# One opening in another order: keys' weights at the head of the queue, rows of scales and POOL's fills moved back, a split taken over by VectorE

## The chip, the cores and the metric

The kernel runs on one core of one Trainium2 chip. It uses TensorE (PE), VectorE (DVE), ScalarE (ACT), GpSimd (POOL) and SyncE (SP), which issues most transfers. The metric is the device time of one execution in microseconds (us); the time given for a kernel is the median of its runs. Each engine works through its own list in the order in which the code writes it, and waits at semaphores for the others.

## What is computed

A gated cross-attention block and a feed-forward block with a dynamic mask, each added to x. Cut to what matters:

```python
# x: (2, 1024, 256), ctx: (2, 77, 256), 16 heads of 64
xn = layer_norm(_layernorm(x), ln_in_g, ln_in_b)
cn = layer_norm(ctx, ln_ctx_g, ln_ctx_b)
q = xn @ Wq
k, v = split(cn @ Wkv)                     # Wkv: (256, 2048)
k, v = concat(k, null_k), concat(v, null_v)   # 78 keys
q = l2_normalize(q) * q_scale
k = l2_normalize(k) * k_scale
attn = softmax(q @ k.T * 8)
x = x + tanh(g_xattn) * layer_norm((attn @ v) @ Wo, ln_out_g, ln_out_b)
xc = _layernorm(x)
# up to 3 steps of relu(xc @ Wm.T) * active @ Wp.T; a mask of the
# 1024 chosen of 3072 columns decides whether a later step counts
x = x + tanh(g_ffn) * ffn(xc)
```

## The kernel before

x is held as 16 tiles of 128 tokens by 256 (`resid`, four loads of four tiles), and turned (transposed) in 8 chunks of two tiles. To keep float32 accuracy with the fast matmul format, operands are split into a high half (a rounded copy, on ACT) and a low half (the rest, a subtraction on VectorE or POOL); a product is then three matmuls (`three`, L1453 to L1455).

The opening, whose order the change touches:

- SP's queue (L482 to L504): context `cx`, three rows of scales (`rows` 4 to 6: q_scale, k_scale, the null value), the first 512 columns of the keys' weights (`Wkv_s`), the first four tiles of x, the other 512 columns, `wq_raw`, the values' weights, more of x, and so on.
- ACT's queue: four rows of the layer norms' gains (L661), then the two gates (L662, L663), each spread over 128 partitions. POOL issues the null key.
- The context is normalised (VectorE `context_norm`, L1048; ACT L699), turned by TensorE (`context_turn`), scaled into `cT`. Ahead of and behind these TensorE runs dummy turns (`keep_busy`, L1709). `turn_parameters` (L1508) turns all seven rows of parameters in PSUM bank 7; VectorE's `parameters` (L1035, L1036) copies them and forms the product of the scales, `qk`.
- TensorE then makes the keys (L1524, 16 instructions: two per product), turns two chunks of x (`turn_x`, L1473; the second goes into bank 7 and waits for `qk_ready`), makes the values (L1538) and begins with the queries (L1453 to L1455, 12 matmuls per tile).
- ACT copies the keys out (L715), guesses the inverse root for x's norm (L674, L677; VectorE refines the guess), writes the normalised tiles `z` (L694), and makes the high halves of Wq (`wq_high`, L710) and x (`xn_high`, L766).
- VectorE scales each turned chunk into `xf` (`xn_whole`, L1108) and makes the low halves of Wq (L1274); it sums the squares of the keys (L1213) and scales them (L1226). POOL makes the low halves of x (`xn_low`, L561) and fills `KB` (L553) and `VB` (L556, L599) with zeros, which the keys' and values' copies are put into.

The attention steps t = 1 to 15 work on tile t's scores while the probabilities of tile t-1 are turned and multiplied: scores (PE), scaled into `E` by VectorE (L1141), exponentials (ACT), their sum and reciprocal (L1148, L1150), POOL normalises `E` (L567), TensorE turns it, ACT and VectorE split it into `ph` (L830) and `pl` (L1192), TensorE multiplies with the values (L1616, L1618). In steps 1, 3 and 5 a further chunk of x is turned and split too (`TURN`); in steps 1, 6 and 9 the query norms of four tiles are made (`NORMS`; L1121 the maximum, L781 and L784 ACT's guess, L1128 to L1130 its refinement). In step 1 the queries of tile 8 stand in two halves around the accumulation; the second half waits for `xf` of chunk 5.

Every order is written out by hand; nothing is planned by a program.

## Time and profile before

| | |
|---|---|
| median of 3 runs | 333.2 us (333.09 to 333.3) |
| the profiled execution | 333.65 us, its span 331.9 us |
| PE busy | 321.3 us, 97% of the span |
| DVE, ACT, POOL busy | 68%, 50%, 37% |
| the chain that ended last | PE 83%, DVE 10%, DMA 2%, ACT 2% |
| HBM read, written | 11.58 MB, 2.10 MB |

The page gives each engine's busy share and the chain of work that ended last, followed back from the last instruction. The timeline gives each instruction (or a run of equal ones) with its start, its length and, in brackets, how long the engine had been idle ahead of it and what ended that. An engine that is idle while another one sets the end costs nothing; so the idle times of TensorE, which is busy nearly all the time, are the ones to read first, and then whoever ends them.

### The profile page before, as it was taken

What the parts mean: (1) busy time and instruction counts of PE and PEld (TensorE: products, weight loads), DVE (VectorE), ACT (ScalarE), POOL (GpSimd) and SP (SyncE); (2) the same over time, 40 slices, a digit from 0 to 9 for tenths busy, and PEclk for the clock granted to TensorE, in tenths of its full rate; (3) what the DMA queues carried; (4) which work ended last, traced back from release to release, by engine and by line L of the source; (5) the groups of instructions that cost most, each with busy time, mean ns of one, the idle gap of its engine ahead of it and who ended that gap; (6) DMA issues with size and microseconds to landing.
All of it is one profiled execution on the core that took longest, in us unless ns stands there. A gap on an engine that the chain in (4) does not pass through costs nothing.

```text
span 331.9 us, 5047 instructions
## 1 busy us (share of the span) xinstructions
PE 321.3 (97%) x1886; PEld 284.8 (86%) x1886; DVE 224.2 (68%) x511; ACT 164.5 (50%) x339; POOL 121.2 (37%) x122
## 2 busy tenths in 40 slices
PE   7889999999899999999999999999999999999995
PEld 6278898789789888989888889998889998889994
DVE  4389986456676878887778865568576675543680
ACT  3489864475354465464665544235455425542411
POOL 4353011006314632966244752350531522830121
PEclk9999999999999999999999999999999999999998
DMA  3993000070000000000000000000000019100011
GB/s 108 395 342 111 1 2 0 0 253 1 0 2 0 1 2 0 3 1 0 2 0 3 0 0 2 0 2 0 0 3 1 2 47 235 35 0 2 0 65 67
DMA packets 10275, 14.02 MB, mean 42 GB/s; under 512 B 1259, under 2 KB 8841, under 8 KB 10121
## 3 DMA queue, kind: packets, MB, share of 16 engines
q1 hardware_dynamic: 9889, 13.66, 12.7%
q8 instruction: 16, 0.26, 0.3%
q14 instruction: 10, 0.08, 0.1%
q10 hardware_dynamic: 296, 0.01, 0.0%
q0 software_dynamic: 64, 0.01, 0.0%
HBM read 11.58 MB, written 2.10 MB: 41 GB/s over the span
## 4 chain that ended last, share of the span: by engine, by line
PE 83%; DVE 10%; DMA 2%; ACT 2%; SPq 1%; issue 1%; POOL 0%; POOLq 0%; DVEq 0%; ACTq 0%
PE ps L1453 18%; PE ps L1455 17%; PE ps L1454 17%; PE ps L1616 10%; PE ps L1618 5%; PE ps L1638 5%; PE ps L1587 3%; DMA Wkv_s<-in_L_xattn_Wkv_dram 2%; PE ps L1569 2%; PE ps L1524 2%; DVE small L1090 1%; PE ps L1653 1%; DVE small L1113 1%; DVE kn L1226 1%; DVE Wql L1274 1%; PE ps L1473 1%
## 5 line engine op out<-in xcount | busy, mean ns | idle before, releaser
L567 POOL TENSOR_TENSOR E<-E,small 128x1248 f32<-128x1248 f32 x16 | 36.4, 2275 | 83.8 <-DVE small L1150 83.8
L1616 PE MATMUL ps<-VW,ph 128*128 128x512 f32 x160 | 58.7, 403 | 0.0
L830 ACT ACTIVATE ph<-ps 128x512 fp32r<-128x512 f32 (+1 forms) x48 | 23.5, 526 | 60.8 <-PE ps L1638 60.8
L1618 PE MATMUL ps<-VW,pl 128*128 128x256 f32 x160 | 44.9, 281 | 0.0
L1192 DVE TENSOR_TENSOR pl<-ps,ph 128x512 fp32r<-128x512 f32 (+1 forms) x48 | 27.4, 599 | 20.6 <-ACT ph L830 20.6
L1616 PEld LDWEIGHTS ps<-VW,ph 128*128 128x128 f32 x160 | 30.1, 188 | 6.9 <-issue 0.2
L1453 PE MATMUL ps<-Ah,xnh 128*128 128x390 f32 (+1 forms) x96 | 33.9, 353 | 0.0
L1454 PE MATMUL ps<-Al,xnh 128*128 128x390 f32 (+1 forms) x96 | 33.8, 352 | 0.0
L1455 PE MATMUL ps<-Ah,xnl 128*128 128x390 f32 (+1 forms) x96 | 33.8, 352 | 0.0
L1141 DVE TENSOR_TENSOR E<-ps,small 128x390 f32<-128x390 f32 (+1 forms) x48 | 27.2, 587 | 7.2 <-PE ps L1455 6.4
L561 POOL TENSOR_TENSOR xnl<-xf,xnh 128x512 fp32r<-128x512 f32 x8 | 11.2, 1394 | 54.8 <-ACT xnh L766 54.8
L1618 PEld LDWEIGHTS ps<-VW,pl 128*128 128x128 f32 x160 | 30.3, 189 | 0.3
L1453 PE MATMUL ps<-Wqh,xnh 128*128 128x512 f32 x64 | 26.8, 419 | 2.2 <-DVE xf L1108 1.3
L1453 PE MATMUL ps<-Wph,hh_a 128*128 128x256 f32 x96 | 27.7, 289 | 0.0
L1454 PE MATMUL ps<-Wpl,hh_a 128*128 128x256 f32 x96 | 27.1, 283 | 0.0
L1455 PE MATMUL ps<-Wph,hl_a 128*128 128x256 f32 x96 | 27.1, 283 | 0.0
L1245 DVE SCALAR_TENSOR_TENSOR hl_a<-ps,hh_a 128x512 fp32r<-128x512 f32 x24 | 16.4, 682 | 14.3 <-ACT hh_a L853 14.3
L1455 PE MATMUL ps<-Wqh,xnl 128*128 128x512 f32 x64 | 25.2, 393 | 0.0
L1454 PE MATMUL ps<-Wql,xnh 128*128 128x512 f32 x64 | 25.1, 391 | 0.0
L1148 DVE TENSOR_REDUCE small<-E 128x16 f32<-128x1248 f32 x16 | 23.1, 1446 | 0.4 <-ACT E L797 0.4
L853 ACT ACTIVATE hh_a<-ps 128x512 fp32r<-128x512 f32 x24 | 14.3, 598 | 17.7 <-PE ps L1455 17.7
L1638 PE MATMUL ps<-ident,E 128*128 128x128 f32 x160 | 22.7, 272 | 0.0
(204 smaller groups left out, 793.9 us busy)
## 6 DMA issues: line engine op xcount, KB each, us to landing
resid<-in_x_dram SPq DMA_DIRECT2D x4, 512.0 KB, 7.4
w_c<-in_L_ffn_Wc_dram SPq DMA_DIRECT2D x2, 768.0 KB, 7.6
out_dram<-yo SPq DMA_DIRECT2D x3, 512.0 KB, 7.9
Wkv_s<-in_L_xattn_Wkv_dram SPq DMA_DIRECT2D x2, 512.0 KB, 6.7
wq_raw<-in_L_xattn_Wq_dram SPq DMA_DIRECT2D x1, 1024.0 KB, 9.7
Wkv_s<-in_L_xattn_Wkv_dram SPq DMA_DIRECT2D x1, 1024.0 KB, 11.6
wqT<-in_L_xattn_WqT_dram SPq DMA_DIRECT2D x1, 1024.0 KB, 14.2
Wo_s<-in_L_xattn_Wo_dram SPq DMA_DIRECT2D x1, 1024.0 KB, 16.2
```

Source lines behind the costliest of these rows:

```text
L567: pool.tensor_tensor(E[:, t % 2, 0:PACK].rearrange("p (h j) -> p h j", h=HEADS), E[:, t % 2, 0:PACK].rearrange("p (h j) -> p h j", h=HEADS ...
L830: act.activation(ph[:, k0:k1, :], ps[:, BT[n % 2], 0:P * (k1 - k0)].rearrange("p (m t) -> p m t", t=P), ACT.Copy).then_inc(p_hi, 1)
L1141: dve.tensor_tensor(E[:, t % 2, KEYS * h0:KEYS * (h0 + n)].rearrange("p (h j) -> p h j", h=n), ps[:, BS[g], 0:KEYS * n].rearrange("p (h j) ...
L1148: do(dve.tensor_reduce(den[:, t % 2, :], E[:, t % 2, 0:PACK].rearrange("p (h j) -> p h j", h=HEADS), AX.X, ALU.add))
L1192: dve.tensor_tensor(pl[:, k0:k1, :], ps[:, BT[n % 2], 0:P * (k1 - k0)].rearrange("p (m t) -> p m t", t=P), ph[:, k0:k1, :].bitcast(F32), A ...
L1245: dve.scalar_tensor_tensor(hl[f][:, j, :], ps[:, hidden_bank(n), :], 0.0, hh[f][:, j, :].bitcast(F32), ALU.max, ALU.subtract).then_inc(h_l ...
L1453: pe.matmul(dst, lh, rh, start=first, stop=False)
L1454: pe.matmul(dst, lh, rl, start=False, stop=False)
L1455: return pe.matmul(dst, ll, rh, start=False, stop=last)
L1616: pe.matmul(ps[:, BV, :], ph[:, m, :], VW[b][:, m, :, :].rearrange("p a c -> p (a c)"), start=m == 0, stop=False)
L1618: mm = pe.matmul(ps[:, BV, 0:D], pl[:, m, :], VWh[b][:, m, :], start=False, stop=m == KT - 1)
L1638: mm = pe.transpose(ps[:, BT[n % 2], P * (m - k0):P * (m - k0) + P], E[:, s % 2, P * m:P * m + P], ident[:, :])
```

## The change

Seven things are moved or cut anew:

1. SP's queue: context, the whole of the keys' weights in one transfer (one semaphore `wk_in` instead of two), x's first tiles, Wq, then the three rows of scales, the values' weights. The gates leave ACT's queue and stand in SP's ahead of the last two pieces of x.
2. The parameters are turned in two parts: the four rows of gains after 20 dummy turns instead of 26 (`turn_gains`, copied by VectorE's `gains`), the scales behind the keys (`turn_scales`, VectorE's `scales`). `cT` waits for the gains alone; the second turn of x still waits for `qk_ready`, which `scales` gives. The dummy turns are 20 + 6 + 6 instead of 26 + 2 + 2.
3. VectorE: the low half of Wq's first part stands ahead of the scales, the second part and x's first low half (`xn_low(0)`, POOL's before) behind the first `xn_whole`, then the keys' sums. Queries wait for Wq's low halves one by one.
4. POOL: the fill of `KB` waits for the context's turn; two of VB's four fills wait for x's first low half.
5. ACT: all four `z` in a row behind both copies of keys 0, both high halves of Wq next; the values' second copy ahead of the key norms; each copy of the values waits for its own fills.
6. Attention step 1: VectorE's `xn_whole` ahead of the sum of exponentials, ACT's `xn_high` ahead of the query norm's guess.
7. `t == TPB + 1` is written for `t == 9` (the same number).

```diff
@@ SP
             sp.dma_start(cx[:, :, :], ctx_in.rearrange("b j d -> j b d")).then_inc(ctx_dma, 16)
+            wkv_v = Wkv.rearrange("(k p) n -> p k n", p=P)
+            sp.dma_start(Wkv_s[:, :, 0:INNER], wkv_v[:, :, 0:INNER]).then_inc(wk_in, 16)
+            x_load(0)
+            sp.dma_start(wq_raw[:, :, :], Wq.rearrange("(k p) n -> p k n", p=P)).then_inc(wq_in, 16)
...
             for a, src in twice:
...
-            sp.dma_start(Wkv_s[:, :, 0:512], wkv_v[:, :, 0:512]).then_inc(wk_in[0], 16)
-            x_load(0)
-            sp.dma_start(Wkv_s[:, :, 512:INNER], wkv_v[:, :, 512:INNER]).then_inc(wk_in[1], 16)
-            sp.dma_start(wq_raw[:, :, :], Wq.rearrange("(k p) n -> p k n", p=P)).then_inc(wq_in, 16)
...
+                sp.dma_start(gates[:, 0:1], g_xattn.partition_broadcast(P)).then_inc(gate_in, 16)
+                sp.dma_start(gates[:, 1:2], g_ffn.partition_broadcast(P)).then_inc(gate_in, 16)
             x_load(2)
@@ POOL
+            pool.wait_ge(pe_czT, 1)
             pool.memset(KB[:, :, :, :], 0.0).then_inc(zeroed, 1)
             pool.wait_ge(nbx_ready, 1)
-            for i in range(0, PAIRS - 2, 2):
+            for i in range(0, PAIRS - 4, 2):
                 pool.memset(VB[:, i:i + 2, :, :], 0.0).then_inc(zeroed, 1)
...
-            xn_low(0)
-            pool.memset(VB[:, PAIRS - 2:, :, :], 0.0).then_inc(zeroed, 1)
+            pool.wait_ge(xn_lo, 1)
+            for i in range(PAIRS - 4, PAIRS, 2):
+                pool.memset(VB[:, i:i + 2, :, :], 0.0).then_inc(zeroed, 1)
             xn_low(1)
@@ ACT
-            act.dma_start(gates[:, 0:1], g_xattn.partition_broadcast(P)).then_inc(gate_in, 16)
-            act.dma_start(gates[:, 1:2], g_ffn.partition_broadcast(P)).then_inc(gate_in, 16)
...
             def context_turned():
-                act.wait_ge(qk_ready, 1)
+                act.wait_ge(gb_ready, 1)
...
-                act.wait_ge(zeroed, 1 + PAIRS // 2)
+                act.wait_ge(zeroed, 1 + (i0 + n + 1) // 2)
...
             first_norm()
-            first_z(0, 0, 2)
             keys(0, (1,))
-            first_z(0, 2, 4)
+            first_z(0)
+            wq_high(0)
+            wq_high(1)
             squared_keys(0)
-            wq_high(0)
             xn_high(0)
-            wq_high(1)
             keys(1)
             squared_keys(1)
             values(0)
+            values(1)
             key_norms()
             xn_high(1)
-            values(1)
+            values(2)
             squares(0)
-            values(2)
...
+                if t in TURN:
+                    xn_high(TURN[t])
                 if t in NORMS:
                     query_norms(NORMS[t])
-                if t in TURN:
-                    xn_high(TURN[t])
@@ VectorE
-            def parameters():
+            def gains():
                 dve.wait_ge(pe_par, 1)
-                do(dve.tensor_copy(par[:, 0:11], ps[:, 7, 0:11]))
+                dve.tensor_copy(par.rearrange("p (k a) -> p k a", k=DK)[:, :, 0:4],
+                                ps[:, 7, 0:14].rearrange("p (k a) -> p k a", k=DK)[:, :, 0:4]).then_inc(gb_ready, 1)
+                dve.wait_ge(gb_ready, 1)
+
+            def scales():
+                dve.wait_ge(pe_par, 2)
+                do(dve.tensor_copy(par[:, 4:7], ps[:, 7, 20:23]))
                 dve.tensor_scalar(qk, sc2[:, 0:1], sc2[:, 1:2], SCALE, ALU.mult, ALU.mult).then_inc(qk_ready, 1)
...
+            def xn_low(c):
+                dve.wait_ge(xn_hi, c + 1)
+                dve.tensor_tensor(xnl[c][:, :, :], xf[:, :, :], xnh[c][:, :, :].bitcast(F32),
+                                  ALU.subtract).then_inc(xn_lo, 1)
...
             first_norm()
+            wq_low(0)
+            scales()
             xn_whole(0)
+            wq_low(1)
+            xn_low(0)
             key_sums(0)
-            for h in range(DK):
...
+                if t in TURN:
+                    xn_whole(TURN[t])
                 if t == 1:
                     sum_exps(t)
-                if t in TURN:
-                    xn_whole(TURN[t])
@@ TensorE
+                        if i == 0 and n == 0:
+                            pe.wait_ge(wq_lo, k + 1)
...
                 pe.wait_ge(cT_ready, DK)
+                pe.wait_ge(wk_in, 16)
                 for n in range(2):
-                    pe.wait_ge(wk_in[n], 16)
...
-            keep_busy(26)
-            turn_parameters()
-            keep_busy(2)
+            keep_busy(20)
+            turn_gains()
+            keep_busy(6)
             context_turn()
-            keep_busy(2)
+            keep_busy(6)
             keys(0)
             keys(1)
+            turn_scales()
             turn_x(0)
```

VectorE in the opening, from x's statistics to the key sums, as the list stands before (small<-resid is x's norm, Wql Wq's low half, ksq the keys' squares):

```order
L1081 SCALAR_TENSOR_TENSOR small<-small 128x4 [waits dve_chain]
L1108 TENSOR_SCALAR xf<-ps,small 128x256 [waits pe_xT,nbx_ready]
L1108 TENSOR_SCALAR xf<-ps,small 128x256
L1213 TENSOR_REDUCE small<-ksq 78x16 [waits k_squared]
L1274 TENSOR_TENSOR Wql<-wq_raw,Wqh 128x1024 [waits wq_hi,dve_chain]
L1274 TENSOR_TENSOR Wql<-wq_raw,Wqh 128x1024 [waits wq_hi]
L1213 TENSOR_REDUCE small<-ksq 78x16 [waits k_squared]
L1217 TENSOR_SCALAR small<-small 78x32 [waits dve_chain]
```

and in the changed kernel:

```order
L1086 SCALAR_TENSOR_TENSOR small<-small 128x4 [waits dve_chain]
L1272 TENSOR_TENSOR Wql<-wq_raw,Wqh 128x1024 [waits wq_hi,nbx_ready]
L1041 COPY small<-ps 128x3 [waits pe_par]
L1042 TENSOR_SCALAR small<-small 128x1 [waits dve_chain]
L1113 TENSOR_SCALAR xf<-ps,small 128x256 [waits pe_xT]
L1113 TENSOR_SCALAR xf<-ps,small 128x256
L1272 TENSOR_TENSOR Wql<-wq_raw,Wqh 128x1024 [waits wq_hi]
L1277 TENSOR_TENSOR xnl_62<-xf,xnh_61 128x512 [waits xn_hi]
L1218 TENSOR_REDUCE small<-ksq 78x16 [waits k_squared]
```

The scales' copy and product (L1041, L1042) and the whole of `xf` now stand behind the first low half of Wq; the key sums stand behind x's low half.

TensorE in the opening, from the turn of the parameters to the turns of x, before:

```order
L1508 MATMUL ps<-ident,rows 128x7 [waits par_in,gb_in]
L1509 MATMUL ps<-ident,rows 128x4
L1709 MATMUL ps<-ident 128x128 x2
L1515 MATMUL ps<-ident,cz 128x77 [waits cz_ready]
L1515 MATMUL ps<-ident,cz 128x77 x3
L1709 MATMUL ps<-ident 128x128 x2
L1524 MATMUL ps<-Wkv_s,cT 77x512 [waits wk_in0,cT_ready]
L1524 MATMUL ps<-Wkv_s,cT 77x512
L1524 MATMUL ps<-Wkv_s,cT 77x512 [waits wk_in1]
```

and in the changed kernel:

```order
L1522 MATMUL ps<-ident,rows 128x4 [waits gb_in]
L1523 MATMUL ps<-ident,rows 128x4
L1727 MATMUL ps<-ident 128x128 x6
L1533 MATMUL ps<-ident,cz 128x77 [waits cz_ready]
L1533 MATMUL ps<-ident,cz 128x77 x3
L1727 MATMUL ps<-ident 128x128 x6
L1542 MATMUL ps<-Wkv_s,cT 77x512 [waits wk_in,cT_ready]
L1542 MATMUL ps<-Wkv_s,cT 77x512 x3
L1542 MATMUL ps<-Wkv_s,cT 77x512 [waits wk_in,cT_ready]
L1542 MATMUL ps<-Wkv_s,cT 77x512 x3
L1527 MATMUL ps<-ident,rows 128x7 [waits par_in]
L1488 MATMUL ps<-ident,z 128x128 [waits z_first]
```

The scales' turn (L1527) went from ahead of the context to behind the keys, dummy turns went from ahead of the gains to between the steps, and the keys wait once for all their weights.

VectorE in attention step 1, from the last low half of the probabilities to the next tile's scores, before (xf is chunk 5 of x):

```order
L1192 TENSOR_TENSOR pl<-ps,ph 128x256 [waits p_hi]
L1148 TENSOR_REDUCE small<-E 128x16 [waits exped]
L1150 RECIPROCAL small<-small 128x16 [waits dve_chain]
L1108 TENSOR_SCALAR xf<-ps,small 128x256 [waits xn_lo,xn_hi,pe_xT]
L1108 TENSOR_SCALAR xf<-ps,small 128x256
```

and in the changed kernel:

```order
L1197 TENSOR_TENSOR pl<-ps,ph 128x256 [waits p_hi]
L1113 TENSOR_SCALAR xf<-ps,small 128x256 [waits xn_lo,xn_hi,pe_xT]
L1113 TENSOR_SCALAR xf<-ps,small 128x256
L1153 TENSOR_REDUCE small<-E 128x16 [waits exped]
L1155 RECIPROCAL small<-small 128x16 [waits dve_chain]
```

The two writes of `xf` changed places with the sum of exponentials and its reciprocal; the query norm's operations follow behind in both.

## Rows read from the trace of the kernel before

**Rows 1.** Timeline of TensorE, opening: start us, length us, what [idle before]
```profile
7.39 0.38 PE L1709 MATMUL ps<-ident 128*128 128x128 f32 x2
9.08 1.91 PE L1524 MATMUL ps<-Wkv_s,cT 128*77 128x512 f32 x4 [1.30 <-DMA Wkv_s<-in_L_xattn_Wkv_dram]
11.79 5.38 PE L1524 MATMUL ps<-Wkv_s,cT 128*77 128x512 f32 x12 [0.80 <-DMA Wkv_s<-in_L_xattn_Wkv_dram]
17.00 1.04 PE L1473 MATMUL ps<-ident,z 128*128 128x128 f32 x8
...
23.17 0.47 PE L1453 MATMUL ps<-Wqh,xnh 128*128 128x512 f32 x1 [0.93 <-DVE Wql L1274]
```
**Rows 2.** Timeline of TensorE, attention step 1 and the next accumulation
```profile
86.89 0.49 PE L1453 MATMUL ps<-Wqh,xnh 128*128 128x512 f32 x1 [1.32 <-DVE xf L1108]
...
94.12 0.39 PE L1616 MATMUL ps<-VW,ph 128*128 128x512 f32 x1
```
**Rows 3.** SP's queue; a window (busy, clock, DMA share, GB/s); DMA list (us to landing)
```profile
0.73 0.41 SPq L482 DMA_DIRECT2D cx<-in_ctx_dram  x1
...
3.14 0.42 SPq L489 DMA_DIRECT2D Wkv_s<-in_L_xattn_Wkv_dram  x1
...
4.50:5.00 0.50, 0.50 (x5) 0.50 (x4) 0.50 (x1) 0.14 (x1) 0.50 (x1) 1.00 0.03 2
...
small<-in_g_ffn_dram ACTq DMA_DIRECT2D x1, 0.5 KB, 5.0
```
**Rows 4.** Timeline of POOL: a fill, a low half of x, normalising, a batch
```profile
2.91 2.20 POOL L553 MEMSET KB<- 128x2496 f32 x1
...
19.53 1.28 POOL L561 TENSOR_TENSOR xnl<-xf,xnh 128x512 fp32r<-128x512 f32 x1 [1.45 <-ACT xnh L766]
...
89.46 2.28 POOL L567 TENSOR_TENSOR E<-E,small 128x1248 f32<-128x1248 f32 x1
...
183.53 5.61 POOL L595 TENSOR_TENSOR Wpl<-wp_raw,Wph 128x256 fp32r<-128x256 f32 x8
```
**Rows 5.** Timeline of VectorE: opening, attention step 1, step 10
```profile
3.99 1.14 DVE L1055 TENSOR_SCALAR small<-small 77x2 f32<-77x2 f32 x1
...
25.87 3.46 DVE L1226 TENSOR_TENSOR kn<-kn,small 78x1024 f32<-78x1024 f32 x2
...
84.25 1.44 DVE L1148 TENSOR_REDUCE small<-E 128x16 f32<-128x1248 f32 x1
...
85.89 0.94 DVE L1108 TENSOR_SCALAR xf<-ps,small 128x256 f32<-128x256 f32 x2
...
87.55 0.23 DVE L1128 TENSOR_TENSOR small<-small 128x64 f32<-128x64 f32 x1 [0.61 <-ACT small L784]
...
89.63 1.22 DVE L1113 TENSOR_REDUCE small<-sq_a 128x16 f32<-128x1024 f32 x1 [0.87 <-ACT sq_a L774]
...
93.12 1.29 DVE L1192 TENSOR_TENSOR pl<-ps,ph 128x512 fp32r<-128x512 f32 x2 [0.56 <-ACT ph L830]
...
188.50 0.66 DVE L1181 SCALAR_TENSOR_TENSOR small<-small 128x2 f32<-128x2 f32 x1
189.19 0.16 DVE L1182 SCALAR_TENSOR_TENSOR small<-small 128x2 f32<-128x2 f32 x1
```
**Rows 6.** Timeline of ACT, opening: keys' copy, root guess, z, z, Wq's high half
```profile
11.03 0.59 ACT L715 ACTIVATE kn<-ps 77x512 f32<-77x512 f32 x1 [2.89 <-PE ps L1524]
12.48 0.21 ACT L674 ACTIVATE small<-small 128x4 f32<-128x4 f32 x1 [0.87 <-DVE small L1039]
...
13.76 1.09 ACT L694 ACTIVATE z<-resid,small 128x256 f32<-128x256 f32 x2 [0.83 <-DVE small L1081]
...
15.23 1.08 ACT L694 ACTIVATE z<-resid,small 128x256 f32<-128x256 f32 x2
...
17.16 1.04 ACT L710 ACTIVATE Wqh<-wq_raw 128x1024 fp32r<-128x1024 f32 x1
```
**Rows 7.** VectorE's line of Wq's low half: ns min/median/max, first and last start
```profile
L1274 DVE TENSOR_TENSOR Wql<-wq_raw,Wqh x2: 1212/1617/2022, 19.9 to 21.8; 128x1024 fp32r<-128x1024 f32 x2
```

More of the change, by code:

```diff
@@ L290, in flamingo_block @@
         x_in = [sem(f"x_in{g}") for g in range(len(XG))]
-        gate_in, wq_in, wv_in, wo_in, wqT_in, ctx_dma, par_in, nullk_in, wm_in, wc_in = map(
-            sem, ("gate_in", "wq_in", "wv_in", "wo_in", "wqT_in", "ctx_dma", "par_in", "nullk_in", "wm_in",
+        gate_in, wq_in, wk_in, wv_in, wo_in, wqT_in, ctx_dma, par_in, nullk_in, wm_in, wc_in = map(
+            sem, ("gate_in", "wq_in", "wk_in", "wv_in", "wo_in", "wqT_in", "ctx_dma", "par_in", "nullk_in", "wm_in",
                   "wc_in"))
         y_out = [sem(f"y_out{c}") for c in range(CH)]
-        wk_in = [sem(f"wk_in{n}") for n in range(2)]
         y_last = sem("y_last")
@@ L317, in flamingo_block @@
         gb_in, qk_ready, kss_ready, kr_guess = map(sem, ("gb_in", "qk_ready", "kss_ready", "kr_guess"))
+        gb_ready = sem("gb_ready")
         filled, pe_par, z_first = sem("filled"), sem("pe_par"), sem("z_first")
@@ L487, in _ @@
                              src.unsqueeze(1).to_broadcast([1, 2, HD])).then_inc(par_in, 16)
-            wkv_v = Wkv.rearrange("(k p) n -> p k n", p=P)
-            sp.dma_start(Wkv_s[:, :, 0:512], wkv_v[:, :, 0:512]).then_inc(wk_in[0], 16)
-            x_load(0)
-            sp.dma_start(Wkv_s[:, :, 512:INNER], wkv_v[:, :, 512:INNER]).then_inc(wk_in[1], 16)
-            sp.dma_start(wq_raw[:, :, :], Wq.rearrange("(k p) n -> p k n", p=P)).then_inc(wq_in, 16)
             sp.dma_start(Wkv_s[:, :, INNER:], wkv_v[:, :, INNER:]).then_inc(wv_in, 16)
@@ L1064, in context_turned @@
                 dve.wait_ge(pe_czT, 1)
-                dve.wait_ge(qk_ready, 1)
                 dve.tensor_scalar(cT[:, 1, :], ps[:, 6, 0:B * J], cx_gb[:, 0, 1:2], cx_gb[:, 1, 1:2],
@@ L1263, in partition_ids, with wq_low @@
                 do(dve.tensor_scalar(pid, srch[:, 10:11], 1.0, None, ALU.add))
+            def wq_low(h):
+                dve.wait_ge(wq_hi, h + 1)
+                dve.tensor_tensor(Wql[:, h, :], wq_raw[:, h, :], Wqh[:, h, :].bitcast(F32),
+                                  ALU.subtract).then_inc(wq_lo, 1)
+            def xn_low(c):
+                dve.wait_ge(xn_hi, c + 1)
+                dve.tensor_tensor(xnl[c][:, :, :], xf[:, :, :], xnh[c][:, :, :].bitcast(F32),
+                                  ALU.subtract).then_inc(xn_lo, 1)
             context_norm()
-            parameters()
+            gains()
             context_turned()
@@ L1269, in _ @@
             first_norm()
+            wq_low(0)
+            scales()
             xn_whole(0)
+            wq_low(1)
+            xn_low(0)
             key_sums(0)
-            for h in range(DK):
-                dve.wait_ge(wq_hi, h + 1)
-                dve.tensor_tensor(Wql[:, h, :], wq_raw[:, h, :], Wqh[:, h, :].bitcast(F32),
-                                  ALU.subtract).then_inc(wq_lo, 1)
             key_sums(1)
@@ L1345, in _ @@
                     query_norms(NORMS[t])
-                if t == 9:
+                if t == TPB + 1:
                     hidden_low(n + 1)
@@ L1351, in _ @@
                     add_ffn(y)
-                if n is not None and t != 9:
+                if n is not None and t != TPB + 1:
                     hidden_low(n + 1)
@@ L1482, in queries @@
                         pe.wait_ge(xn_lo, c + 1)
-                    if i == 0:
-                        pe.wait_ge(wq_lo, DK)
-                    elif i == 1:
+                    if i == 1:
                         pe.wait_ge(k_copied, 4)
@@ L1503, in queries, with turn_gains, turn_scales @@
                     mm.then_inc(pe_q, 1)
-            def turn_parameters():
+            def turn_gains():
                 pe.wait_ge(gb_in, 16 * 4)
+                pe.transpose(ps[:, 7, 0:4], rows[0:4, 0:P], ident[0:4, 0:4])
+                pe.transpose(ps[:, 7, 7:11], rows[0:4, P:2 * P], ident[0:4, 0:4]).then_inc(pe_par, 1)
+            def turn_scales():
                 pe.wait_ge(par_in, 16 * 3)
-                pe.transpose(ps[:, 7, 0:7], rows[0:7, 0:P], ident[0:7, 0:7])
-                pe.transpose(ps[:, 7, 7:11], rows[0:4, P:2 * P], ident[0:4, 0:4]).then_inc(pe_par, 1)
+                pe.transpose(ps[:, 7, 16:23], rows[0:7, 0:P], ident[0:7, 0:7]).then_inc(pe_par, 1)
             def context_turn():
```

## The prediction

> **What bounds the kernel now.** I read the page first: TensorE is busy for 97% of the span and carries 83% of the chain that ended last, so only TensorE's idle time can be won. The timeline of TensorE gives that idle time with its cause. Behind the start there are three larger gaps in the opening: 1.30 and 0.80 us for the two halves of the keys' weights and 0.93 us for the second low half of Wq [rows 1]. A fourth gap, 1.32 us at 86.89, stands in the first attention step: the second half of a query tile waits until VectorE has written chunk 5 of x into xf [rows 2]. From there to the last microseconds it shows only one gap above 0.1 us, which the change does not touch. So at most about 3 + 1.3 us are open, and the question is which engine is late next.
>
> **The queue.** The rows of scales stand between context and keys' weights, and the weights are issued at 3.14; the context at 0.73 takes 0.41 us [rows 3]. Straight behind it the weights are issued at about 1.2, 1.9 us sooner. Long after that issue the transfer engines are still idle (share 0.03 at 4.5 to 5.0), while one gate, 128 elements of 4 bytes, takes 5.0 us to land [rows 3]. The gates leave ACT's queue and the rows of scales go behind Wq, so both things that stood ahead of the weights are gone. How early they land is not in the trace. Lower bound of the gain: the issue alone, 1.9 us, plus x (512 KB) that no longer stands between the halves. The halves and x land in a row, 2.71 us from 9.08 to 11.79 for two such pieces [rows 1], so 1.35 us each; the whole weights land at 11.75 - 1.9 - 1.35 = 8.5. Upper bound: the idle stretch vanishes too, about 1.6 us more, 6.9. I take a value near 7.5; what TensorE needs is only 8.2, as follows.
>
> **Context and dummy turns.** The fill of KB (2.20 us from 2.91) and a 77x2 TENSOR_SCALAR that takes 1.14 us end together at 5.1 [rows 4, 5]; the like small operations take 0.16 [rows 5]. With the fill held back the context is about 1 us sooner. It does not reach the end: 32 dummy turns stand where 30 stood, all ahead of the keys, and in order. Two take 0.38 and the last pair ended at 7.77 [rows 1], so keys start at 8.15, whenever the weights are there. The 16 instructions of the keys then run without a gap, (17.00 - 11.79)/12 = 0.434 us each [rows 1], to 15.1. On that sum alone 1.9 us would be won.
>
> **What is late next: the scales.** The second turn of x still waits for the product of the scales (its bank held the parameters), and that product now comes on VectorE behind Wq's first low half, which waits for ACT. ACT's list [rows 6]: first half of the keys out at 8.15 + (11.03 - 9.08) = 10.1 and its copy 0.59 long; root guess from 10.65; z could start 1.28 later, 11.9 (12.48 to 13.76), but the second half's copy comes first, four instructions later, at 11.85. Copy and four z take 1.47 (13.76 to 15.23) + 1.08 = 2.55, to 14.4; Wq's first high half 1.04, to 15.45. VectorE's low half is 1.21 when nothing stands against it [rows 7], to 16.65; scales two small operations, 0.4, to 17.05. TensorE has turned x once by 15.7 and so waits some 1.35 us there, a gap that is new. Second turn and values: the first turn to the end of the values was 23.17 - 0.93 - 17.00 = 5.24, less 0.45 for the first turn, so 4.8, and queries start at 21.85 instead of 23.17 [rows 1]. VectorE has the other low half and x's by then (17.05 + 0.95 for xf + 1.21 + 0.65 = 19.9), so that wait is gone. **The opening gives 1.3 us.**
>
> Is anything behind it later? VectorE's list from Wq's low half to the scaled keys ran from 19.9 to 29.33 in the trace. It gains the scales (0.4), xf (0.95), a key sum (1.22, like the reduce in [rows 5]) and x's low half (0.65, half of 1.21), and loses 0.8 of blocked time in [rows 7]: 11.85 us from 15.45 is 27.3, or 28.1 if the one-input kss operation waits for VB's fills as the one at 3.99 did. That is 1.2 to 2.0 us sooner, which keeps up. VB's last two fills start behind x's low half, near 20; the last values' copies wait for them, and TensorE needs those only behind two query tiles, near 27. x's low half leaves POOL, where it took 1.28 [rows 4]; nobody there waits for it. The gates now stand before the last two pieces of x: at worst they cost 5 us of queue there, and the queue ran ahead of its users by more; ACT asks for them near 70 us. Both cost 0.
>
> **The first attention step.** VectorE writes xf before the sum of exponentials: the sum took 84.25 to 85.69 and xf began at 85.89 [rows 5]. xf now starts at 84.25 and ends at 85.2, and TensorE is free at 85.57 (86.89 - 1.32), so that gap of 1.32 us goes [rows 2]. The sum and its reciprocal end near 86.85, one us later than before. ACT takes the chunk's high half at once (before the query norm's guess), so POOL takes the low half at 86.0 to 87.3 and normalises at once, 2.28 us [rows 4], to 89.6. In the trace POOL normalised only at 89.46, behind the query norm at 87.55 [rows 4, 5]. Now the query norm's products, both inputs in SBUF, fall into POOL's operation.
>
> What such a meeting costs, rows show: Wq's first low half took 2.02 us beside POOL's subtraction and 1.21 alone; the 128x2 product at 188.50 took 0.66, to the end of POOL's 183.53 batch, and the next one 0.16 [rows 4, 5, 7]. So the products wait until 89.6. From the first product to the low half of the probabilities VectorE took 93.12 - 87.55 = 5.57, of which 0.87 + 0.56 were waits [rows 5]: 4.14 of work. It then reaches that low half at 93.75 and ends it at 94.4; the first accumulation of the next tile needs it. TensorE did that at 94.12 and would, 1.32 earlier, want it at 92.8 [rows 2]. So the gap is not removed but moved: 94.4 against 94.12, **a loss of 0.25 us where 1.32 were to be won.** The bounds of this term are -1.32 (no meeting) and +1.05 (below).
> The Trainium skill, SBUF — State Buffer, section Who interferes with whom, states that a VectorE instruction with two SBUF inputs contends with a GpSimd instruction that reads SBUF, the second one fully blocking, and not with one that only writes. By that rule the moved fills cost the low halves nothing and the term is +0.25; against it stands no row here. Without it, the term would be -1.32.
>
> **Sum.** The profiled execution took 333.65 us (span 331.9), 0.45 above the median of 333.2; a shift of TensorE's list passes into either unchanged. -1.3 + 0.25 = -1.05, so 333.2 - 1.05 = 332.15, rounded to 332.1.
>
> **Rivals.**
> - *No meeting at the first step* (POOL starts later, or VectorE's products come first): both gains stand, 333.2 - 1.3 - 1.3 = 330.6. For it: a shift of a few tenths in ACT's guess would do; against it: POOL is ready at 87.3, VectorE's products at 87.55 at the earliest. 22%.
> - *Both of VectorE's operations wait*: the one-input maximum ahead of the guess also falls behind POOL's normalising. Then ACT's guess starts at 89.8, products at 90.35, low half done at 95.15, +1.05: 332.95. 10%.
> - *The queue doesn't start sooner*, so the change doesn't do what it says: only the issue moves. x behind a whole 1 MB lands at most 1.9 - 1.35 = 0.6 us sooner, the root guess moves from 12.48 to 11.9 instead of 10.65 [rows 6], everything down to the scales is 1.25 late, and the opening gives 0.1: 333.2 + 0.2, within 333.0 to 333.5. 14%.
> - *Slower: the rows of gains arrive late.* TensorE now asks for them after 20 turns instead of 26, 1.2 us sooner, and their packets run beside 1 MB of weights instead of an idle stretch. Every engine's opening hangs on that turn. The turn stands twelve dummies of 0.19, itself and the context's turn (some 0.5) ahead of the keys' 8.15, so near 5.4. Each us past that delays keys by one: from 6.5 on the sum of -1.05 is used up, from 7.1 the loss can be measured. If the last of them needed the gate's 5.0 us [rows 3] and were issued near 2 (behind three others on ACT, which takes 0.2 to 0.5 each), it would land at 7 or, with the weights beside it, 8: 2.1 late on the mean, 333.2 + 2.1 - 1.05 = 334.25. Against it: they are four pieces of 1 KB, not 128 of 4 bytes. 7%.
> The Trainium skill, DMA: Bandwidth & Descriptors, section Queues, rings and completion order, states that each DMA engine takes turns between queues packet by packet. By that rule the gains wait for one packet of weights, not for 1 MB, and the forecast stands; no row here shows the two side by side.
>
> **How the numbers follow.** Forecast 45% (own range 331.6 to 332.6), rivals 22, 10, 14 and 7%, 2% elsewhere. The range from 330.3 to 333.4 takes in all but the slower rival and the tails. A measurement here tells about 0.2%, 0.67 us: faster means under 332.53, slower over 333.87. Faster: forecast nearly whole (42) and the first rival (22), 64%; same: 3 + 10 + 14 + 1 = 28%; slower 8%.
>
> **What would show it.** Keys in one row of 16 from about 8.2. A TensorE gap of 1 to 1.5 us before the second turn of x, released by VectorE's scales. Queries at 21.5 to 22.2 with no wait for Wq's low half. No gap before the second half of the ninth query tile, but one of about 1.5 us at the next tile's first accumulation, a query-norm product on VectorE of some 1.5 to 2 us, and POOL's normalising beside it. Wrong: keys later than 9, no gap at the scales, products of 0.23 us, or a gains turn that waits.

## The result, and the profile after

The changed kernel takes 331.76 us (median, 331.00 to 331.87) against 333.25 for the kernel before measured beside it: ratio 0.9948, 95% interval 0.9937 to 0.9958. The forecast was 332.1, with 331.6 to 332.6 as its own range. The profiled execution took 331.69 us, its span 329.9 (before: 333.65 and 331.9).

Timeline of TensorE in the opening after the change (start us, length us, what, in brackets the idle time ahead and what ended it), to be read beside [rows 1]:

```profile
1.52 4.51 PE L1727 MATMUL ps<-ident 128*128 128x128 f32 x20 [1.52 <-POOL ident L548]
6.64 0.22 PE L1522 MATMUL ps<-ident,rows 4*128 4x4 f32 x1 [0.61 <-DMA rows<-in_L_xattn_ln_ctx_b_dram]
...
6.85 0.87 PE L1727 MATMUL ps<-ident 128*128 128x128 f32 x6
...
8.63 7.09 PE L1542 MATMUL ps<-Wkv_s,cT 128*77 128x512 f32 x16
...
17.62 0.63 PE L1488 MATMUL ps<-ident,z 128*128 128x128 f32 x4 [1.16 <-DVE small L1042]
...
22.18 0.50 PE L1468 MATMUL ps<-Wqh,xnh 128*128 128x512 f32 x1
...
38.92 1.36 PE L1587 MATMUL ps<-KB,wqT 128*128 128x156 f32 x9
```

The keys are one row of 16 from 8.63, the two waits for their weights are gone, and so is the wait ahead of the queries. Two waits are new: 0.61 us for the gains' rows and 1.16 us for the scales.

The windows say where the weights went. Columns: stretch, its length, busy time of PE, PEld, DVE, ACT, POOL, granted clock, DMA share, GB/s. First the kernel before, then after:

```profile
2.50:5.50 3.00, 3.00 (x16) 3.00 (x15) 2.13 (x5) 1.59 (x3) 2.60 (x2) 1.00 0.05 4
```
```profile
2.50:5.50 3.00, 3.00 (x16) 3.00 (x15) 1.35 (x7) 1.32 (x3) 0.42 (x1) 1.00 0.99 363
```

Three microseconds in which the transfer engines moved 4 GB/s now carry 363.

The first attention step, timelines of TensorE, VectorE and POOL after, beside [rows 2, 4, 5]:

```profile
84.06 0.40 PE L1468 MATMUL ps<-Wqh,xnh 128*128 128x512 f32 x1
...
92.55 0.47 PE L1634 MATMUL ps<-VW,ph 128*128 128x512 f32 x1 [1.27 <-DVE pl L1197]
...
82.89 0.98 DVE L1113 TENSOR_SCALAR xf<-ps,small 128x256 f32<-128x256 f32 x2
...
85.44 0.62 DVE L1126 TENSOR_SCALAR small<-small 128x64 f32<-128x64 f32 x1
86.67 1.65 DVE L1133 TENSOR_TENSOR small<-small 128x64 f32<-128x64 f32 x1 [0.61 <-ACT small L785]
...
90.22 1.57 DVE L1146 TENSOR_TENSOR E<-ps,small 128x468 f32<-128x468 f32 x3
91.72 1.28 DVE L1197 TENSOR_TENSOR pl<-ps,ph 128x512 fp32r<-128x512 f32 x2
...
84.72 1.29 POOL L563 TENSOR_TENSOR xnl<-xf,xnh 128x512 fp32r<-128x512 f32 x1 [5.66 <-ACT xnh L767]
85.97 2.28 POOL L569 TENSOR_TENSOR E<-E,small 128x1248 f32<-128x1248 f32 x1
```

The gap ahead of the second half of the query tile is gone (84.06 has no bracket) and one of 1.27 us stands at the next tile's first accumulation. The first query-norm product takes 1.65 us instead of 0.23: it ends at 88.32, just behind POOL's normalising (85.97 + 2.28 = 88.25).

TensorE's list after against before: the first product of the queries 0.99 us sooner (23.17, now 22.18), the last group of products of the opening 1.35, the accumulation (94.12, now 92.55) 1.57, a product of the feed-forward part (191.80, now 190.31) 1.49. That last group of the opening, before and after, waits 0.28 us for VectorE in both:

```profile
64.76 1.56 PE L1587 MATMUL ps<-Wo_s,VB 128*128 128x256 f32 x6 [0.28 <-DVE VW L1239]
```
```profile
63.41 1.56 PE L1605 MATMUL ps<-Wo_s,VB 128*128 128x256 f32 x6 [0.28 <-DVE VW L1244]
```

From the feed-forward part to the last store nothing moves. The medians differ by 1.49 too. The spans differ by 2.0; the other 0.5 lies behind the last store and does not return in the medians.

### The profile page after: what moved, and what is told of

It is laid out like the page before. It is cut to its first block, busy times and chain, and to the rows that moved or that the text cites. A ratio compares the mean times of both kernels' runs of the same rounds, so it can differ in the third digit from the quotient of the medians.

```text
span 329.9 us, 5052 instructions
## 1 busy us (share of the span) xinstructions
PE 321.1 (97%) x1889; PEld 285.0 (86%) x1889; DVE 224.6 (68%) x513; ACT 164.5 (50%) x339; POOL 119.1 (36%) x121
## 4 chain that ended last, share of the span: by engine, by line
PE 88%; DVE 6%; ACT 3%; DMA 1%; issue 1%; ACTq 0%; POOL 0%; POOLq 0%; DVEq 0%
PE ps L1468 19%; PE ps L1470 18%; PE ps L1469 18%; PE ps L1634 10%; PE ps L1636 5%; PE ps L1656 5%; PE ps L1605 4%; PE ps L1587 3%; DMA rows<-in_L_xattn_ln_ctx_b_dram 1%; PE ps L1556 1%; PE ps L1542 1%; PE ps L1671 1%; PE ps L1488 1%; PE ps L1824 1%; ACT ck L999 1%
## 5 line engine op out<-in xcount | busy, mean ns | idle before, releaser
L563 POOL TENSOR_TENSOR xnl<-xf,xnh 128x512 fp32r<-128x512 f32 x7 | 9.0, 1292 | 49.9 <-ACT xnh L767 49.9
```

## Experiments

Times are medians; ratios are to the kernel before, run beside each. Its medians were 333.39, 333.49 and 333.67 in the three groups of runs (e1 to e4, e5 to e8, e9 to e12).

### e1 and e2: each part alone

e1 is the kernel before with this edit; e2 is the changed kernel with it undone.

```diff
 # VectorE                      # ScalarE
+if t in TURN: xn_whole(...)   +if t in TURN: xn_high(...)
 if t == 1: sum_exps(t)         if t in NORMS: query_norms(...)
-if t in TURN: xn_whole(...)   -if t in TURN: xn_high(...)
```

> The kernel before with only the reorder of the first attention step (VectorE's x of the next tile ahead of the sums, ScalarE's high half ahead of the query norms). Theory (the 1.32 us gap of TensorE at 86.89 is closed and comes back as about 1.3 us at the next tile's first product with the values, 94 us): between 0.3 us shorter and 0.25 us longer than the kernel before, 332.9 to 333.5, ratio 0.999 to 1.001, with a gap of 1.1 to 1.6 us there. Rival (the reorder gives its 1.32 us for good and the opening less than it seems): 331.9, ratio 0.996.

> The changed kernel with the reorder of the first attention step undone, so only the opening is changed. Theory (the opening alone carries the gain, 1.35 us at the start of the first attention step in the trace): 331.8 to 332.0, ratio 0.9955 to 0.9965, with TensorE's gap back before the second half of the next query tile, about 1.3 us at 85.5. Rival (the opening's lead is eaten later unless the step is reordered too): ratio above 0.998.

Measured: e1 333.04 us, 0.9986 (0.9977 to 0.9995); e2 331.64 us, 0.9951 (0.9935 to 0.9967). The two gains, 0.35 and 1.75 us, add up to 2.1, more than the 1.49 of the whole change; the intervals are too wide to say that they do not add up (0.9986 times 0.9951 is 0.9937, the edge of the whole's interval). The traces tell the parts apart better. Timeline of e1, TensorE and VectorE:

```profile
93.85 0.47 PE L1616 MATMUL ps<-VW,ph 128*128 128x512 f32 x1 [1.27 <-DVE pl L1192]
...
87.98 1.65 DVE L1128 TENSOR_TENSOR small<-small 128x64 f32<-128x64 f32 x1 [0.61 <-ACT small L784]
...
91.53 1.58 DVE L1141 TENSOR_TENSOR E<-ps,small 128x468 f32<-128x468 f32 x3
93.02 1.28 DVE L1192 TENSOR_TENSOR pl<-ps,ph 128x512 fp32r<-128x512 f32 x2
```

93.85 against 94.12 [rows 2]: the reorder is worth 0.27 us, out of 1.32. e2's timeline has a 1.31 us gap before the second half of the query tile, as [rows 2] had. Its keys start at 8.07, where the changed kernel's profiled execution has 8.63, since the gains' rows came sooner; from the keys' start to the last group of the opening TensorE's list is equally long in both (54.77 and 54.78 us; before 55.68). So the openings of single executions are compared from there in what follows.

### e3: the meeting taken away

```diff
+if t == 2: query_norms(1)      # behind probs_low(t - 1, 2)
-if t in NORMS: query_norms(NORMS[t])
+if t in NORMS and t > 1: query_norms(NORMS[t])
```

> The changed kernel with VectorE's three products of the query norms (group 1) moved from the first attention step to the second, behind its last low half of probabilities, so that they no longer meet GpSimd's normalisation. Theory (the meeting holds VectorE from 86.7 to 88.3 and that is the gap of 1.27 us at 92.55): the first scaling of step 2 starts at 88.8 to 89.1 instead of 90.22, the gap is gone, 1.0 to 1.3 us shorter than the changed kernel, 330.4 to 330.8, ratio to the kernel before 0.9915 to 0.9927. Rival 1 (VectorE waits for ScalarE's squares or TensorE's scores in any case): the gap stays above 0.8 us and the time within 0.4 us of the changed kernel. Rival 2 (the products delay step 2 instead): the gap moves to step 2, time within 0.3 us.

Measured: 330.88 us, 0.9921 (0.9900 to 0.9942), an interval that just overlaps the changed kernel's. VectorE's timeline of e3:

```profile
88.35 0.42 DVE L1172 TENSOR_TENSOR ob<-ps,ob 128x256 f32<-128x256 f32 x1 [0.89 <-ACT ob L804]
89.27 1.22 DVE L1118 TENSOR_REDUCE small<-sq_a 128x16 f32<-128x1024 f32 x1 [0.49 <-ACT sq_a L775]
90.40 1.57 DVE L1146 TENSOR_TENSOR E<-ps,small 128x468 f32<-128x468 f32 x3
...
95.39 0.21 DVE L1133 TENSOR_TENSOR small<-small 128x64 f32<-128x64 f32 x1
```

The product takes 0.21 us where it stands alone, and VectorE now waits for others (0.89 and 0.49) instead of being waited for. TensorE shows no gap above 0.1 us from 65 to 190. All this stands 1.41 us late: in this execution the opening ran differently (64.82 where the changed kernel has 63.41), so 90.40 is 88.99, inside the expected 88.8 to 89.1. From the last group of the opening to the feed-forward product TensorE's list is 125.64 us long (64.82 to 190.46) instead of 126.90 (63.41 to 190.31): 1.26 us less, the size of the gap. What happened in that opening:

```profile
1.53 4.53 PE L1729 MATMUL ps<-ident 128*128 128x128 f32 x20 [1.53 <-POOL ident L548]
6.48 0.26 PE L1524 MATMUL ps<-ident,rows 4*128 4x4 f32 x1 [0.42 <-DMA rows<-in_L_xattn_ln_ctx_b_dram]
...
6.78 1.54 PE L1729 MATMUL ps<-ident 128*128 128x128 f32 x6
...
9.91 7.23 PE L1544 MATMUL ps<-Wkv_s,cT 128*77 128x512 f32 x16
```

Six dummy turns behind the wait for the gains took 1.54 us, where the changed kernel's took 0.87; the keys began at 9.91. By these durations TensorE was still at the lower of its two clock levels (1.2 and 2.4 GHz); the profile's column of the granted clock reads 1.00 there. That became e11 and e12.

### e4: the scales ahead of Wq's low half

```diff
-wq_low(0)
 scales()
+wq_low(0)
```

> The changed kernel with the copy of the rows of scales ahead of the low half of Wq's first half on VectorE. Theory (the 1.16 us gap of TensorE at 17.62 stands only because the scales wait behind that low half, which starts at 15.93): the second turn of x follows the first without a gap, the queries start at 21.2 to 21.5 instead of 22.45, but the turn of the second normalised keys is set by VectorE's scaling of the keys, which ends at 27.98 whatever TensorE does, so a new gap of 0.5 to 0.7 us stands there and only 0.4 to 0.6 us stay: 331.2 to 331.4, ratio 0.9935 to 0.9945. Rival 1 (all of it stays): 330.6, ratio 0.992. Rival 2 (the low half that is now later holds the queries): same time as the changed kernel, 0.9955.

Measured: 331.78 us, 0.9962 (0.9947 to 0.9978): rival 2's number. The gap of 1.16 is gone and the queries start at 20.66 (21.63 in e2, whose opening is the changed kernel's), but TensorE's timeline then shows

```profile
27.65 0.76 PE L1570 MATMUL ps<-ident,kn 78*128 78x78 f32 x8 [0.38 <-DVE kn L1231]
...
38.41 2.39 PE L1587 MATMUL ps<-KB,wqT 128*128 128x156 f32 x16 [0.28 <-DVE Al L1238]
```

and the last group of the opening at 63.00, 54.82 us behind the keys' start. All of it is given back, not half. My theory had the right mechanism and stopped one wait too early: VectorE works from 15.5 to 41 almost without a pause, every user in that stretch waits for it in the end, and the scales ahead of the low half made VectorE's list no shorter.

### e5: the context's turn ahead of the gains

```diff
-keep_busy(20); turn_gains(); keep_busy(6); context_turn(); keep_busy(6)
+keep_busy(24); context_turn(); turn_gains(); keep_busy(6)
```

> The changed kernel with 24 dummy turns, then the context's turn, the turn of the gains, and six dummies (before: 20, gains, six, context, six). Theory (the gains' rows land at 6.1 to 6.6 and hold TensorE for 0.5 us, and the six dummies behind them hold the context, which is ready at 6.65): context's turn near 6.7, gains behind it, keys at 8.0 to 8.2 instead of 8.63, 0.4 to 0.6 us shorter than the changed kernel, 331.2 to 331.4, and with the engine turning until the rows are there its slow dummies (0.25 us each instead of 0.145) cannot return. Rival 1 (the fill of KB, which starts with the context's turn, holds VectorE's copy of the gains): keys at 9 or later, 0.5 us or more longer. Rival 2 (what follows the keys does not move, because Wq lands late): 331.7.

Measured: 331.15 us, 0.9931 (0.9918 to 0.9943). The context's turn comes at 6.72 (a wait of 0.48 for the context itself), the keys at 8.19, 0.44 us sooner than in the changed kernel's profile, and the opening's last group at 62.98, 0.43 sooner: what is won ahead of the keys reaches the end, since keys, z and Wq's halves move together and VectorE's list starts sooner. How much the new order wins is less sure. The interval overlaps the changed kernel's, and e2's keys start at 8.07 without this edit.

### e6: Wq's high half where ScalarE was idle

```diff
 first_norm()
+wq_high(0)
 keys(0, (1,)); first_z(0)
-wq_high(0)
 wq_high(1)
```

> The changed kernel with ScalarE's first high half of Wq right behind x's root guess, ahead of the second copy of the keys. Theory (from 15.93 on VectorE works without a pause and is what bounds the opening; its idle 3.60 us ahead of that is where Wq's first low half could stand): the low half runs at 12.6 to 13.8, the scales at 15.8, the gap of 1.16 us before the second turn of x goes, VectorE's row behind it starts 0.8 to 0.9 us sooner and so does everything up to the first attention step: 330.8 to 331.0, ratio 0.992 to 0.993. Rival 1 (Wq has not landed by 11.6, or z is later and TensorE waits for it): gain under 0.3 us, 331.5 or more. Rival 2 (ScalarE's row bounds, which has the same work): no change.

Measured: 330.85 us, 0.9926 (0.9905 to 0.9948). VectorE's and TensorE's timelines:

```profile
12.28 1.23 DVE L1272 TENSOR_TENSOR Wql<-wq_raw,Wqh 128x1024 fp32r<-128x1024 f32 x1 [0.25 <-ACT Wqh L711]
15.61 0.16 DVE L1041 COPY small<-ps 128x3 f32<-128x3 f32 x1 [2.11 <-PE ps L1527]
15.80 0.21 DVE L1042 TENSOR_SCALAR small<-small 128x1 f32<-128x1 f32 x1
16.20 0.99 DVE L1113 TENSOR_SCALAR xf<-ps,small 128x256 f32<-128x256 f32 x2 [0.18 <-PE ps L1488]
...
15.50 1.29 PE L1488 MATMUL ps<-ident,z 128*128 128x128 f32 x8
```

The low half lies in VectorE's idle stretch, xf starts at 16.20 instead of 17.39, and the two turns of x are one group of eight. Where e4 reordered VectorE's dense stretch and won nothing, taking 1.2 us out of it wins some 0.8: from the keys' start (8.33) to the opening's last group (62.24) it is 53.91 us instead of 54.78.

### e7 and e8: who held the transfer engines

e7 is the kernel before with the gates' loads moved; e8 is the changed kernel with them moved back.

```diff
 # e7; e8 is the reverse, on the changed kernel
-act.dma_start(gates...)         # ScalarE's queue, behind the gains
+sp.dma_start(gates...)          # SyncE's queue, ahead of x_load(2)
```

> The kernel before with one edit: the two loads of the gates go from ScalarE's queue to SyncE's, ahead of the last pieces of x. It tells why the transfer engines stood still from 2.5 to 5.65 us. Theory A (the gates' 256 pieces of 4 bytes hold the engines, whatever SyncE has issued): data flow from about 3.5, both gaps before the keys (1.30 and 0.80 us) are gone, keys at 7.8 to 8.2, 331.7 to 332.4. Theory B (SyncE's own three rows of scales ahead of the weights hold them): the stretch stays idle, both gaps stay, 333.1 to 333.5.

> The changed kernel with one edit undone: the two loads of the gates are back on ScalarE's queue, behind the rows of gains. Theory A (the gates' 256 pieces of 4 bytes hold the engines): data of the keys' weights stop until 5 us or later, keys at 9.5 to 10.5 instead of 8.63, 332.6 to 333.5. Theory B (the rows of scales were the cause, and they stand behind now): weights as in the changed kernel, 331.5 to 332.0.

Measured: e7 332.37 us, 0.9967 (0.9954 to 0.9979); e8 334.95 us, 1.0032 (1.0016 to 1.0049). Windows of e7, then of e8, columns as above:

```profile
2.50:4.00 1.50, 1.50 (x9) 1.50 (x8) 0.75 (x2) 0.89 (x1) 1.50 (x2) 1.00 0.13 36
4.00:5.50 1.50, 1.50 (x10) 1.50 (x9) 1.07 (x3) 0.30 (x2) 1.10 (x1) 1.00 0.67 169
```
```profile
4.00:6.00 2.00, 2.00 (x10) 1.65 (x8) 1.23 (x9) 1.15 (x4) 0.00 (x0) 1.00 1.01 403
6.00:8.00 2.00, 1.74 (x18) 1.67 (x18) 0.72 (x3) 0.76 (x2) 0.26 (x1) 1.00 0.41 106
```

In e7 the data come at 4 us instead of 5.65, so the gates held them; the stretch up to 4 stays empty, and there the rows of scales and the issue at 3.14 are left. TensorE's two waits shrink:

```profile
8.20 1.94 PE L1524 MATMUL ps<-Wkv_s,cT 128*77 128x512 f32 x4 [0.42 <-ACT cT L705]
10.70 5.38 PE L1524 MATMUL ps<-Wkv_s,cT 128*77 128x512 f32 x12 [0.56 <-DMA Wkv_s<-in_L_xattn_Wkv_dram]
```

0.42 us are now for the context, 0.56 are left of the weights. The gates alone are worth 1.1 us in the order of the kernel before. In e8 theory A is right about the cause and wrong about the place: the weights, issued before the gates, flow at 403 GB/s and the keys start at 8.31, but from 6 to 8 us, with the gates' 256 pieces of 4 bytes still under way (they land 6.8 and 8.6 us after their issue at 2.14 and 2.59), x and Wq crawl at 106, where the changed kernel has 388 in the same window. TensorE, and last a window of the same execution (columns as above):

```profile
19.27 0.66 PE L1488 MATMUL ps<-ident,z 128*128 128x128 f32 x4 [3.01 <-DVE small L1042]
19.73 6.03 PE L1556 MATMUL ps<-cT,Wkv_s 128*128 128x154 f32 x32
...
20.00:23.00 3.00, 3.00 (x13) 3.00 (x13) 2.97 (x5) 2.65 (x4) 1.18 (x1) 0.50 1.12 335
```

The gap at the scales grows from 1.16 to 3.01 and the 32 instructions of the values take 6.03 us instead of 4.37. The second loss is the clock's: behind those 3.01 us of idle time TensorE's granted clock reads 0.50 (1.2 GHz) from 20 to 23 us, and 13 instructions take the time in which the changed kernel does 26. Ten of the twelve executions have a mean granted clock of 0.990 to 0.995 and take 334.25 to 336.44 us; the two at 1.000 take 333.19 and 333.36. So in the two executions without the fall the new order, with the gates left where they were, wins next to nothing against the kernel before (333.49), and with the fall of the clock it is a loss.

### e9: KB's fill at the start again

```diff
-pool.wait_ge(pe_czT, 1)
 pool.memset(KB...)
```

> The changed kernel with GpSimd's fill of KB back at the start, without its wait for the context's turn. Theory (the fill holds VectorE's 77x2 operation at 4.60 to about 5.1, 0.35 us; the context is then ready near 7.0, and its turn stands behind the gains' turn and six dummies at 7.57 anyway): no change, 331.5 to 332.0, keys at 8.6. Rival (the context is a whole us later, as the 1.14 us of the kernel before suggests): context's turn near 7.7, keys at 8.8 or later, 331.9 to 332.3.

Measured: 331.46 us, 0.9936 (0.9923 to 0.9950), no slower than the changed kernel. The 77x2 operation takes 0.62 us, to the end of the fill (2.90 + 2.20), instead of 0.17, and the context is ready at 7.0, ahead of its turn. Holding the fill back is worth nothing while the gains' rows come at 6.5.

### e11 and e12: the dummy turns and the clock

```diff
-keep_busy(20); turn_gains(); keep_busy(6); context_turn()
+keep_busy(26); turn_gains(); context_turn()                  # e11
+keep_busy(10); turn_gains(); keep_busy(6); context_turn()    # e12
```

> The changed kernel with 26 dummy turns ahead of the gains and none behind them, the same number in all. Theory (TensorE's clock rises at some time between 4.3 and 6.1, and only where the engine is still turning; with 20 dummies it can stop at 6.0 before the rise, as in one profile where the next turns took 0.25 us each up to 10 us): TensorE turns until 6.9, so the rise always comes in time; keys at 8.4 to 8.7, median 331.5 to 331.9, no execution above 332.5. Rival (the late rise has another cause): again some executions near 333.7.

> The changed kernel with 10 dummy turns ahead of the gains instead of 20, so that TensorE stands idle from about 3.9 until the rows of gains are there (6.1 to 6.6). Theory (the idle stretch puts off the rise of TensorE's clock): the dummies and the context's turn behind the gains take twice as long, keys at 9.6 to 10.0 instead of 8.63 and the first of them slow too, 333.0 to 333.8 in all or nearly all executions. Rival (the clock rises at its time whatever the engine does): keys at 8.6, 331.6 to 331.9.

Measured: e11 331.20 us (330.88 to 331.52), 0.9931 (0.9917 to 0.9944); e12 333.97 us (332.87 to 334.51), 1.0007 (0.9996 to 1.0018). TensorE in e11, then in e12:

```profile
1.53 4.89 PE L1727 MATMUL ps<-ident 128*128 128x128 f32 x26 [1.53 <-POOL ident L548]
...
7.68 7.09 PE L1542 MATMUL ps<-Wkv_s,cT 128*77 128x512 f32 x16
```
```profile
6.29 0.27 PE L1522 MATMUL ps<-ident,rows 4*128 4x4 f32 x1 [2.37 <-DMA rows<-in_L_xattn_ln_ctx_b_dram]
...
6.59 1.54 PE L1727 MATMUL ps<-ident 128*128 128x128 f32 x6
...
9.72 7.58 PE L1542 MATMUL ps<-Wkv_s,cT 128*77 128x512 f32 x16
```

Ten dummies fewer cost about 2 us, though the gains' rows came no later: the idle stretch puts off the clock's rise, and all that follows, up to the first keys, runs at about half speed. In e11 the keys start at 7.68, sooner than the expected 8.4 to 8.7, and the median is 0.56 us below the changed kernel's, with overlapping intervals. Its five times lie within 0.7 us. In the kernels with 20 dummies ahead of the gains (the changed one, e2, e3, e4, e6, e9) 7 of 44 executions took over 1 us more than the median; five executions without such a case are too few to show that e11 is rid of them, and only e3's profile shows what such an execution looks like.

### e10: three edits together

e3, e5 and e6 in one kernel.

> The changed kernel with three edits of earlier runs together: the context's turn ahead of the gains with 24 dummies, Wq's first high half early on ScalarE, and the query norms of group 1 in the second attention step. Theory (three places in a row on TensorE's list, 0.45 to 0.6, 0.85 and 1.2 us, which add up): 329.0 to 329.5, ratio 0.987 to 0.989, with no gap of TensorE above 0.5 us behind the keys' start. Rival (the first two are limited by one thing, ScalarE's row behind the keys, so only the larger counts): 329.6 to 330.0.

Measured: 329.32 us (328.95 to 329.39), 0.9868 (0.9853 to 0.9883). TensorE's only waits above 0.2 us behind the start are

```profile
6.55 0.48 PE L1535 MATMUL ps<-ident,cz 77*128 77x77 f32 x4 [0.51 <-ACT cz L700]
...
61.93 1.56 PE L1607 MATMUL ps<-Wo_s,VB 128*128 128x256 f32 x6 [0.28 <-DVE VW L1244]
```

The three add up: 2.4 us under the changed kernel. In the trace two of them stand at full size, 53.90 us from the keys' start (8.03) to the opening's last group, as in e6, and 125.62 from there to the feed-forward product, as in e3; the part of e5 can't be told from the spread of the keys' start.

## Why the prediction was right, and where its terms were off

**The queue: right.** The weights' data flow from 2.5 us and the keys never wait for them; in e11 they are there by 7.68, inside the bounds of 6.9 to 8.5. The text let both causes go at once. e7 and e8 part them: the gates are the larger, and the queue's new order without their move is no gain (e8).

**Keys at 8.15: 8.63.** The dummies are what the keys wait for, as the sum had it, but the rival's mechanism came in: the gains' rows landed at 6.59, not by 5.4. They were 1.2 us late and cost only 0.48, since the term counted all turns at 0.19 us and the twelve behind the gains took 0.13 each (0.72 and 0.80 us, from 6.85 to 7.57 and from 7.83 to 8.63). The rule of that rival, that each microsecond delays the keys by one, was too hard in this execution and too mild in e3's, where the clock had not risen. A gains turn that waits stands among the prediction's own signs of being wrong: it did wait, 0.61 us, and cost little only because the turns behind it were shorter than reckoned. The context was ready 0.37 us sooner (6.65 against 7.02) and not 1 us: its data were there at 3.54, where they were at 2.92 before. That cost nothing, as the sum said.

**The gap at the scales: 1.35 forecast, 1.16 measured.** Same place, same releaser. The low half took 1.22, as reckoned, and started at 15.93 instead of 15.45.

**Queries at 21.85: 22.18, and the opening -1.3: -1.35.** By TensorE's own list only 0.97 to 0.99 us was won at the queries. The rest came later, by VectorE, whose low halves of A (the product of KB and wqT) start 1.33 us sooner, here before and after:

```profile
39.44 2.13 DVE L1233 TENSOR_TENSOR Al<-ps,Ah 128x468 fp32r<-128x468 f32 x4
```
```profile
38.11 2.13 DVE L1238 TENSOR_TENSOR Al<-ps,Ah 128x468 fp32r<-128x468 f32 x4
```

TensorE's next products of KB began at 40.14 before, right behind the first of these low halves, and begin at 38.92 now. So the term is right in size and half right in reason. The prediction's sum for VectorE's list was good (scaled keys at 27.3 to 28.1; they were done at 27.98), but it took that list for something that keeps up, while it sets the opening's end. e4 (TensorE's gap closed, nothing won) and e6 (VectorE's list shortened, some 0.8 won) show it. That the size fits so closely is luck in part: with the same opening e2's profiled execution wins 1.92 us (64.76 to 62.84) and e3's loses 0.06, as the gains' rows and the clock come sooner or later. What holds in all three is the 0.8 to 0.9 us won behind the keys' start (54.77 to 54.91 against 55.68).

**The first step: +0.25 forecast, -0.2 measured** at the accumulation (1.57 less the opening's 1.35), of which 0.08 is given back by the feed-forward part. The meeting, its place and its end are as described: 1.65 us for the product, the gap of 1.27 moved to the next accumulation. The term mis-sized is the work behind it. The prediction started 4.14 us of work at the end of the meeting; from the product's end (88.32) to the low half (91.72) it was 3.4. The wait already holds the first product (0.25 to the next one's start), the three scalings take 1.5 to the low half, not the 1.79 of the kernel before, and the small operations between follow each other 0.2 closer. Of these 0.74 us 0.07 are lost between POOL's end and the product's, and 0.18 because TensorE began 0.83 behind the low half's start instead of 0.65. What is left, 0.5, is the difference between +0.25 and -0.2. The Trainium skill, SBUF — State Buffer, section Who interferes with whom, by which a product with two SBUF inputs waits for a GpSimd instruction that reads SBUF, agrees: 1.65 us beside POOL, 0.21 in e3.

**The rivals.** No meeting: false here, and its price about right, 331.76 to 330.88 in e3 (1.26 us in its trace). Both operations wait: the maximum did (0.62), for POOL's low half of x, but the product stood still until 88.3 in any case, so it cost nothing. The queue not sooner: false, 0.99 against 0.05. The late gains: real, not large enough alone to turn the sign; with TensorE idle for 2.37 us ahead of them (e12) the whole gain is gone.

## What to carry to other kernels

Where two engines take turns at the bound, a gap on the busiest engine is worth only what the other's list is ahead of it: ask which list has no pause, and take work out of that one. When a move fills one gap, look for the next shared input downstream (here VectorE beside GpSimd) and price it from the end of the meeting, with what the wait already holds left out. When transfers or dummy turns at a kernel's head are reordered, check the smallest transfers and whether the first real work still comes behind an unbroken row of matmuls.

## What the runs showed of the hardware

- Two broadcasts of one float to 128 partitions, 256 pieces of 4 bytes and 1 KB in all, cut the loads on another queue from 403 to 106 GB/s for 2 us (e8; without them the changed kernel has 388 in the same window), and emptied the transfer engines for 1.5 us in the kernel before (data from 5.65 us, in e7 from about 4.2).
- A row of 1 KB issued at 1.82 beside the stream of the keys' weights landed 4.77 us later (changed kernel). The Trainium skill, DMA: Bandwidth & Descriptors, section Queues, rings and completion order, has the engines take turns between queues by packets, from which the forecast took that the gains would not be held. No run here took the stream away from beside the gains, so whether it is the cause stays open.
- TensorE's clock rose at a different time in each execution, between 4.3 and about 6 us, though the first dummies started at 1.52 in all. Where the engine stood idle just ahead of that (0.42 us in e3, 2.37 in e12), the turns behind it still took 421 ns each, and the rise came at about 10 us. For the long stretch e12 is the test. For e3's short one the cause stays open: in e8 20 turns of 421 ns and 0.26 us of idle time were followed by turns of 272 to 328 ns. The column of the granted clock reads 1.00 in all these openings; only the durations show the rise. Groups by line, dummies of e6 from 5.0 to 5.5 and of e3 from 9 to 10 us (busy us, mean ns of one):

```profile
L1727 PE MATMUL ps<-ident 128*128 128x128 f32 x3 | 0.5, 272 | 0.0
```
```profile
L1729 PE MATMUL ps<-ident 128*128 128x128 f32 x6 | 1.5, 421 | 0.0
```

421 ns is taken for the lower level (1.2 GHz) and 272 for the full one (2.4 GHz), by the durations alone.

- Later in the kernel the column does show a fall: in e8, behind 3.01 us of idle time, 0.50 from 20 to 23 us, where an instruction of the values took 463 ns instead of 293.
